# A decoder on one core: vector work of the next group's recurrence is placed anew beside the cross attention

## The chip, the cores and the metric

The kernel runs on one core of one Trainium2 chip. The metric is the device time of one execution in microseconds. The core's engines each run their own list of instructions and wait for one another by semaphores: PE (TensorE, matrix products), DVE (VectorE), ACT (ScalarE), POOL (GpSimd) and SP (SyncE, which only issues DMAs here). A profile shows also PEld, the loads of PE's weights.

## The reference, cut to what matters

Two decoder layers, each of three blocks with a layer norm behind it, on 8 sequences of 256 tokens with width 128, and a context of 512 tokens for each. The two blocks that the change touches:

```python
def wkv(time_decay, time_first, k, v):          # block 1, the recurrence
    w = -jnp.exp(time_decay)
    u = time_first
    def step(carry, kv):
        p, q, o = carry
        kt, vt = kv
        no = jnp.maximum(o, u + kt)
        A = jnp.exp(o - no)
        Bc = jnp.exp(u + kt - no)
        out = (A * p + Bc * vt) / (A * q + Bc)
        no2 = jnp.maximum(o + w, kt)
        A2 = jnp.exp(o + w - no2)
        B2 = jnp.exp(kt - no2)
        return ((A2 * p + B2 * vt, A2 * q + B2, no2), out)
...
k = (h * att_mix_k + sx * (1.0 - att_mix_k)) @ att_wk     # sx: h, one token earlier
v = (h * att_mix_v + sx * (1.0 - att_mix_v)) @ att_wv
r = jax.nn.sigmoid((h * att_mix_r + sx * (1.0 - att_mix_r)) @ att_wr)
...
Q, K, V = _proj(x, Wq, bq), _proj(ctx, Wk, bk), _proj(ctx, Wv, bv)   # block 5, 16 heads of 64
attn = softmax(Q @ K.T / sqrt(64))
out = (attn @ V) @ Wo.T
```

The others are a gated attention over tokens and context, a mixture of 8 experts with one chosen, a sparse causal attention with 16 heads, and a mixture of 8 experts with two chosen. All of it is in float32.

## The kernel before, in words

The batch is worked in four groups of two sequences (512 tokens, four tiles of 128). The order of all work is written out by hand, engine by engine; there is no scheduler. The recurrence of the first group stands in a prologue. That of each later group is spread over the group before it (`more` or `more_groups` true): its first part stands in the cross attention, its second in the mixture behind it. In the last group nothing is added, so its cross attention is bare.

The cross attention (functions named `cross_attention`) goes through 8 pairs of heads, j = 0 to 7. In each pair, for tiles t = 0 to 3, PE turns the probabilities of tile t (`turn_probs`, line 890, 16 transposes; called T0 to T3 below), computes the scores of the tile two further on (`scores`, line 872), and behind t = 1 and t = 3 multiplies with the values (`values`, line 908; called V0 and V1). Behind T3 stand the output projection of the pair before (`project_out`, line 917) and the query projection of the pair after next (`project_q`, line 747; not in pair 6, as there are only 8). DVE takes the maximum of each row of scores (`row_max`, line 1911, two for each tile, one per head), copies one of the two turned banks (`turned`, line 1916) and adds the projected products (`add_pair`, line 1920, eight operations). ACT does the exponentials (`exps`, line 1280), copies the other turned bank (line 1085), the context (`keep_context`) and the queries (line 1274).

What holds the work together are these waits:
- T1, T2 and T3 wait until both copies of the turn before are done; V0 and V1 wait for both copies of the turn just ahead of them (`turned_read`).
- T0 of pair j waits until `add_pair(j-2)` is done (`wo_added`), as both use banks 4 and 5; `add_pair(j-2)` stands near the end of pair j-1 on DVE.
- A turn waits for the exponentials of its tile, those for the row maximum of their head.

In between stand the steps for the next group: on DVE in `beside_values(j)`, in the middle of pair j, between the fourth maximum and the copy of T2; on PE in `beside_scores`; on ACT in `pair(j)`; POOL has its own list and follows by semaphores. Before the change: pair 1 moments, pair 2 norm and turn, then the difference of neighbouring tokens (POOL, line 1458), pair 3 key mix and key projection, pair 4 running maximum and value projection, pair 5 the maximum with the own term (`rec_first_max`), pair 6 the key sum and the receptance projection (behind `project_out`), pair 7 the value sum. POOL makes the arguments of all four exponentials (`ex[0]` to `ex[3]`), and ACT adds the decay and the first-term vector as its bias.

Of the kernel before, what the change touches and what calls it, by code (L numbers as in the profile page):

```python
# [8 lines left out]
ALU = mybir.AluOpType  # L9
# [50 lines left out]
def decoder_kernel(  # L60
# [10 lines left out]
    with ExitStack() as stack:  # L71
# [239 lines left out]
        wkv_arg, wkv_exp, change_ready = semaphore("wkv_arg"), semaphore("wkv_exp"), semaphore("change_ready")  # L311
# [154 lines left out]
        def _(pe):  # L466
# [394 lines left out]
            def cross_attention(it, more_groups=True):  # L861
# [68 lines left out]
                def beside_scores(j, t):  # L930
# [6 lines left out]
                    if t == 2 and j in (3, 4) and more_groups:  # L937
                        queries_read(j + 1)
                        rec_project(it + 1, j - 3, 7)
# [10 lines left out]
                    if t == 3 and j == 6 and more_groups:  # L950
                        queries_read(7)
                        rec_project(it + 1, 2, 7)
# [130 lines left out]
        def _(act):  # L1083
# [39 lines left out]
            def rec_exp(n, i):  # L1123
                act.wait_ge(wkv_arg, n * 4 + i + 1)
                if i in (0, 3):
                    shift = decay_w[:, 0:1] if i == 0 else col(R_FIRST)
                    act.activation(ex[i][:, :, :], ex[i][:, :, :], ACT.Exp, bias=shift).then_inc(wkv_exp, 1)
                else:
                    act.activation(ex[i][:, :, :], ex[i][:, :, :], ACT.Exp).then_inc(wkv_exp, 1)
# [141 lines left out]
            def cross_attention(it, more_groups=True):  # L1271
# [16 lines left out]
                def pair(j):  # L1288
                    for t in range(TT):
# [21 lines left out]
                        if t in (1, 2) and j in (5, 6) and more_groups:  # L1311
                            rec_exp(it + 1, 2 * (j - 5) + t - 1)
# [81 lines left out]
        def _(pool):  # L1394
# [61 lines left out]
            def rec_token_change(n):  # L1456
                pool.wait_ge(hT_ready, n * 2 + 1)
                pool.tensor_tensor(dT[:, :, :], hT[:, :, 1:SEQ + 1], hT[:, :, 0:SEQ], ALU.subtract)\
                    .then_inc(change_ready, 1)
                pool.drain()  # L1460

            def rec_value_mix():
# [5 lines left out]
            def rec_key_differences(n):  # L1468
                pool.wait_ge(o_max_ready, n + 1)
                pool.tensor_tensor(ex[0][:, :, :], o_max[:, :, 0:SEQ], o_max[:, :, 1:SEQ + 1], ALU.subtract)\  # L1470
                    .then_inc(wkv_arg, 1)
                pool.tensor_tensor(ex[1][:, :, :], kS[:, :, :], o_max[:, :, 1:SEQ + 1], ALU.subtract)\
                    .then_inc(wkv_arg, 1)

            def rec_own_differences(n):
                pool.wait_ge(o_new_ready, n + 1)
                pool.tensor_tensor(ex[2][:, :, :], o_max[:, :, 0:SEQ], o_new[:, :, :], ALU.subtract)\
                    .then_inc(wkv_arg, 1)
                pool.tensor_tensor(ex[3][:, :, :], kS[:, :, :], o_new[:, :, :], ALU.subtract)\
                    .then_inc(wkv_arg, 1)  # L1480
# [22 lines left out]
            def group(it, more=True):  # L1503
# [26 lines left out]
                if more:  # L1530
                    rec_rstd(it + 1, 1)
                    rec_token_change(it + 1)
                    rec_value_mix()
                    rec_key_differences(it + 1)
                    rec_weighted_values(it + 1)
                    rec_own_differences(it + 1)
# [37 lines left out]
        def _(dve):  # L1574
# [66 lines left out]
            def rec_key_mix(n):  # L1641
                dve.wait_ge(change_ready, n + 1)
# [12 lines left out]

            def rec_first_max():
# [5 lines left out]

            def rec_differences():
                for dst, a, b in ((ex[0], o_max[:, :, 0:SEQ], o_max[:, :, 1:SEQ + 1]),
                                  (ex[1], kS[:, :, :], o_max[:, :, 1:SEQ + 1]),
                                  (ex[2], o_max[:, :, 0:SEQ], o_new[:, :, :]),
                                  (ex[3], kS[:, :, :], o_new[:, :, :])):
                    dve.tensor_tensor(dst[:, :, :], a, b, ALU.subtract).then_inc(wkv_arg, 1)
# [59 lines left out]
            def recurrent(n):  # L1728

                dve.wait_ge(hT_ready, n * 2 + 1)  # L1730
                token_change()
                dve.drain().then_inc(change_ready, 1)
# [3 lines left out]
                dve.drain()  # L1736
                rec_first_max()
# [386 lines left out]
```

## Time and profile before

| | us |
|---|---|
| median of 3 runs | 1212.65 |
| lowest and highest | 1212.64, 1213.25 |
| the profiled execution | 1212.65 |
| its span | 1210.9 |
| PE busy (share of the span) | 1083.6 (89%) |
| PEld busy | 714.9 (59%) |
| DVE busy | 736.4 (61%) |
| ACT busy | 707.4 (58%) |
| POOL busy | 184.4 (15%) |

Busy time is a sum over all stages; where an engine is 60% busy overall it can still be what a stage waits for. The groups repeat: the cross attention of the first group starts near 195, that of the last, bare one near 1069. The rows further down are read as follows: a timeline's row merges instructions of one line that follow each other, and a wait in brackets behind it gives the idle time of the engine ahead of the row and what ended it. Times are from the start of the span. The names in rows are those of the memory a tile lies in: `arena` holds the probabilities and turned probabilities of the cross attention, `big` the four exponentials' arguments, `X` also the sum X1.

### The profile page before, as it was taken

The page shows a single profiled execution, that of the slowest core. Times are in us where ns is not written, and L with a number is a line of the kernel's source. Part 1 is how long each engine was busy: PE and PEld are TensorE (multiplying, and loading weights), DVE is VectorE, ACT ScalarE, POOL GpSimd, SP SyncE. Part 2 cuts the span into 40 slices and gives each one's busy share as a digit, 9 for nine tenths or more (in the row PEclk, how much of TensorE's full clock was granted, in tenths as well). Part 3 has the DMA queues.
Part 4 walks back from the last instruction along what each step waited for, and adds up shares of the span by engine and source line. Part 5 has one row for each costly group of instructions (what it writes and reads, how often), then busy time and mean ns, then how long its engine had stood idle before and what let it go on. Part 6 is the DMA issues. An engine that isn't in the chain of part 4 may idle for free.

```text
span 1210.9 us, 23834 instructions
## 1 busy us (share of the span) xinstructions
PE 1083.6 (89%) x8477; PEld 714.9 (59%) x8477; DVE 736.4 (61%) x2015; ACT 707.4 (58%) x1913; POOL 184.4 (15%) x299
## 2 busy tenths in 40 slices
PE   3789998998989998999798999899979999899957
PEld 1564684554765487455586458555567647745546
DVE  5642575888643265788754237588874417667861
ACT  3361496775654176778455238677755507777724
POOL 4320120212120022022111012020212002200000
PEclk9899999999899999999899999999989999999979
DMA  7400000000000000000000000000000000000000
GB/s 221 138 1 1 1 0 1 11 19 2 1 11 1 0 1 1 10 19 1 2 1 10 1 1 0 1 11 19 2 1 10 1 1 1 0 1 2 2 1 9
DMA packets 21061, 15.59 MB, mean 13 GB/s; under 512 B 871, under 2 KB 18644, under 8 KB 20956
## 3 DMA queue, kind: packets, MB, share of 16 engines
q1 hardware_dynamic: 20956, 14.24, 4.0%
q8 instruction: 59, 0.97, 0.3%
q14 instruction: 46, 0.38, 0.1%
HBM read 13.18 MB, written 1.05 MB: 12 GB/s over the span
## 4 chain that ended last, share of the span: by engine, by line
PE 50%; issue 32%; ACT 6%; DVE 5%; POOL 3%; POOLq 2%; DVEq 1%; SPq 1%; DMA 0%; ACTq 0%
PE ps L718 10%; PE ps L872 5%; PE ps L791 4%; PE ps L908 4%; PE ps L756 3%; PE ps L890 3%; PE ps L750 3%; PE ps L811 2%; PE ps L799 2%; PE ps L747 2%; POOL rstd L1443 2%; ACT arena L1280 2%; PE ps L917 1%; PE ps L731 1%; DVE nmax L1911 1%
## 5 line engine op out<-in xcount | busy, mean ns | idle before, releaser
L1085 ACT ACTIVATE arena<-ps 128x512 f32<-128x512 f32 (+2 forms) x336 | 170.3, 535 | 112.7 <-PE ps L890 56.4
L1911 DVE TENSOR_REDUCE nmax<-ps 128x1 f32<-128x512 f32 x256 | 163.9, 683 | 25.0 <-PE ps L872 24.5
L1280 ACT ACTIVATE arena<-ps,nmax 128x512 f32<-128x512 f32 x256 | 173.6, 685 | 7.9 <-DVE nmax L1911 4.8
L890 PEld LDWEIGHTS ps<-ident,arena 64*128 64x128 f32 x2048 | 76.5, 138 | 82.8 <-issue 42.2
L1916 DVE COPY arena<-ps 128x512 f32<-128x512 f32 x128 | 88.2, 689 | 61.0 <-PE ps L890 61.0
L718 PE MATMUL ps<-big,w1a 128*128 128x512 f32 x256 | 117.3, 603 | 0.0
L890 PE MATMUL ps<-ident,arena 64*128 64x64 f32 x2048 | 92.4, 228 | 11.9 <-ACT arena L1085 6.3
L1249 ACT ACTIVATE arena<-ps,snm 128x136 f32<-128x136 f32 x256 | 91.8, 375 | 5.6 <-DVE snm L1841 5.6
L1441 POOL TENSOR_TENSOR vare<-mv,eps_ln 128x2 f32<-128x2 f32 x64 | 13.5, 210 | 477.0 <-DVE mv L1588 476.4
L718 PEld LDWEIGHTS ps<-big,w1a 128*128 128x128 f32 x256 | 46.3, 189 | 57.5 <-issue 56.5
L1226 ACT ACTIVATE big<-ps 128x512 f32<-128x512 f32 x16 | 9.6, 597 | 116.1 <-PE ps L718 116.1
L791 PE MATMUL ps<-kT,arena 128*128 128x136 f32 x512 | 77.2, 279 | 0.0
L1808 DVE TENSOR_TENSOR big<-XT,ps 128x512 f32<-128x512 f32 x32 | 22.0, 687 | 90.4 <-PE ps L702 90.3
L1920 DVE SCALAR_TENSOR_TENSOR X<-ps,cross_inv,X 128x128 f32<-128x128 f32 x256 | 72.5, 342 | 3.3 <-issue 0.5
L791 PEld LDWEIGHTS ps<-kT,arena 128*128 128x128 f32 x512 | 68.8, 190 | 1.8
L756 PEld LDWEIGHTS ps<-xwT,ctxT 128*128 128x128 f32 x512 | 61.9, 192 | 9.6 <-issue 9.6
L750 PE MATMUL ps<-ctxT,xwT 128*128 128x512 f32 x128 | 65.5, 626 | 0.2 <-ACT ctxT L1085 0.2
L756 PE MATMUL ps<-xwT,ctxT 128*128 128x128 f32 x512 | 64.2, 276 | 0.0
L1519 POOL TENSOR_TENSOR arena<-V,pair_mask 128x512 f32<-128x512 f32 x32 | 34.4, 1076 | 132.1 <-PE ps L811 95.9
L1841 DVE TENSOR_REDUCE snm<-ps 128x4 f32<-128x544 f32 x64 | 46.4, 724 | 11.3 <-PE ps L791 8.4
L1249 ACT ACTIVATION_READ_ACCUMULATOR arena<-ps,snm 128x1 f32 x256 | 53.1, 207 | 0.0
L1443 POOL TENSOR_TENSOR rstd<-vare,neg_half 128x2 f32<-128x2 f32 x72 | 51.1, 710 | 10.2 <-issue 0.2
(354 smaller groups left out, 2113.0 us busy)
## 6 DMA issues: line engine op xcount, KB each, us to landing
ctx<-in_ctx_dram SPq DMA_DIRECT2D x4, 512.0 KB, 4.2
w1a<-in_L_ffn_W_dram SPq DMA_DIRECT2D x1, 2048.0 KB, 9.7
w1b<-in_L_ffn_W_dram SPq DMA_DIRECT2D x1, 2048.0 KB, 12.1
w2b<-in_L_ffn_W_dram SPq DMA_DIRECT2D x8, 256.0 KB, 6.8
X<-in_x_dram SPq DMA_DIRECT2D x4, 256.0 KB, 2.8
out_dram<-Y SPq DMA_DIRECT2D x4, 256.0 KB, 2.4
arena<-in_L_xattn_Wq_dram SPq DMA_DIRECT2D x1, 512.0 KB
arena<-in_L_xattn_Wk_dram SPq DMA_DIRECT2D x1, 512.0 KB
```

Source lines behind the costliest of these rows:

```text
L718: last = pe.matmul(bank(acc[h]), w1a[:, e, h * P:(h + 1) * P], XE[:, e % 2, :], start=(e == 0), stop=(e == E - 1))
L750: pe.matmul(bank(b), xwT[:, 1, j, :], ctxT[:, seq * CTX:(seq + 1) * CTX], start=True, stop=True)\
L756: last = pe.matmul(ps[:, b, k * P:(k + 1) * P], ctxT[:, c * P:(c + 1) * P], xwT[:, 2, j, :], start=True, stop=True)
L791: last = pe.matmul(ps[:, o, c:c + KW], qm[:, u, b * SEQ + tq * P:b * SEQ + (tq + 1) * P], kT[:, k0:k0 + KW], start=False, stop=(tq == QT - 1))
L890: last = pe.transpose(ps[:, 4 + u, o:o + DK], cprob[r, 2 * (t % 2) + h, k * P:(k + 1) * P], ident[r, r])
L1085: return act.activation(dst, src, ACT.Copy)
L1249: last = act.activation(SP_[:, u, t, :], ps[:, 2 * u + t // QT, c:c + KW], ACT.Exp, bias=snm[:, u, t:t + 1], accum_out=srs[:, u, t:t + 1])
L1280: act.activation(cprob[:, 2 * (t % 2) + h, :], bank(2 * (t % 2) + h), ACT.Exp, bias=nmax[:, s:s + 1], accum_out=rsum[:, j % 2, s:s + 1]).t ...
L1443: return pool.tensor_tensor(result[:, r], with_eps[:, r], neg_half[:, r], ALU.pow)
L1911: dve.tensor_reduce(nmax[:, s:s + 1], bank(s % 4), AX.X, ALU.max, negate=True)\
L1916: dve.tensor_copy(cprobT[:, 2 * (t % 2), :], bank(4)).then_inc(cT_even, 1)
L1920: last = dve.scalar_tensor_tensor(out=X1[:, t, :], in0=ps[:, b, t * D:(t + 1) * D], scalar=cross_inv[:, j % 2, 2 * t + h:2 * t + h + 1], i ...
```

## The change

- DVE takes two of the four arguments of the exponentials (`ex[0]` with the decay in it, `ex[3]` with the first-term vector in it) and the difference of neighbouring tokens from POOL. ACT's exponentials have no bias any more.
- On DVE `rec_decayed_max` stands in the middle of pair 5, `rec_first_max` behind pair 5's last reciprocal, `rec_own_key` in the middle of pair 6, `rec_key_sum` in the middle of pair 7, `rec_value_sum` in pair 7 behind the copy of T2.
- On ACT the exponentials 0 and 1 stand together at t = 3 of pair 5, 2 and 3 at t = 2 and t = 3 of pair 6 (before: t = 1 and 2 of pairs 5 and 6).
- On PE the receptance projection stands at t = 2 of pair 6, ahead of T3, not at t = 3.
- On DVE, in every pair of every group, both maxima of a tile stand behind the copy of the turn ahead of them, in tiles 0 and 1.
- POOL waits for the key mix of DVE before it makes the other two mixes.

DVE, first half of a pair of the cross attention (here pair 1), before; 1916 is the copy of a turned bank, 1911 a row maximum:

```order
L1916 COPY arena<-ps 128x512
L1910 REGISTER_ALU
L1911 TENSOR_REDUCE nmax<-ps 128x1
L1916 COPY arena<-ps 128x512
L1910 REGISTER_ALU
L1911 TENSOR_REDUCE nmax<-ps 128x1
L1910 REGISTER_ALU
L1911 TENSOR_REDUCE nmax<-ps 128x1
L1910 REGISTER_ALU
L1911 TENSOR_REDUCE nmax<-ps 128x1
```

The same place now; the lines are one lower (1915 and 1910):

```order
L1915 COPY arena<-ps 128x512
L1909 REGISTER_ALU
L1910 TENSOR_REDUCE nmax<-ps 128x1
L1909 REGISTER_ALU
L1910 TENSOR_REDUCE nmax<-ps 128x1
L1915 COPY arena<-ps 128x512
L1909 REGISTER_ALU
L1910 TENSOR_REDUCE nmax<-ps 128x1
L1909 REGISTER_ALU
L1910 TENSOR_REDUCE nmax<-ps 128x1
```

The second copy, that of T1, has moved behind the second maximum.

DVE at the end of pair 5 and the start of pair 6 in the first three groups, now (before, the copy followed the reciprocal directly); 1919 are the additions of `add_pair`, 1656 is `rec_first_max`:

```order
L1919 SCALAR_TENSOR_TENSOR X<-ps,cross_inv,X 128x128 x8
L1971 RECIPROCAL cross_inv<-rsum 128x8
L1656 SCALAR_TENSOR_TENSOR nTok<-nT,cols,o_max 128x256 x2
L1915 COPY arena<-ps 128x512
L1909 REGISTER_ALU
L1910 TENSOR_REDUCE nmax<-ps 128x1
```

Two operations of 256 columns have come between the reciprocal of pair 5 and the copy of T0 of pair 6.

PE in the second half of pair 6, before and now, as a difference (890 a turn, 872 scores, 917 the output projection, 548 the receptance projection, 908 V1):

```order
 L872 MATMUL ps<-arena 128x512 x2
-L890 MATMUL ps<-ident,arena 128x64 x16
-L872 MATMUL ps<-arena 128x512 x2
-L917 MATMUL ps<-xwT,arena 128x128 x8
 L548 MATMUL ps<-qpT,wr 128x512
+L890 MATMUL ps<-ident,arena 128x64 x16
+L872 MATMUL ps<-arena 128x512 x2
+L917 MATMUL ps<-xwT,arena 128x128 x8
 L908 MATMUL ps<-arena,kv_more 64x256 x8
```

The projection has moved from behind T3 to ahead of it.

The diff, cut to its core:

```diff
         mix_ready, kvr_ps, kvr_ready = semaphore("mix_ready"), semaphore("kvr_ps"), semaphore("kvr_ready")
-        wkv_arg, wkv_exp, change_ready = semaphore("wkv_arg"), semaphore("wkv_exp"), semaphore("change_ready")
+        wkv_arg, wkv_sub, wkv_exp = semaphore("wkv_arg"), semaphore("wkv_sub"), semaphore("wkv_exp")
         o_max_ready, o_new_ready = semaphore("o_max_ready"), semaphore("o_new_ready")
...
                         rec_turn(it + 1, 1, 7)
-                    if t == 2 and j in (3, 4) and more_groups:
+                    if t == 2 and j in (3, 4, 6) and more_groups:
                         queries_read(j + 1)
-                        rec_project(it + 1, j - 3, 7)
+                        rec_project(it + 1, (3, 4, 6).index(j), 7)
                     if t == 3 and 0 < j < PAIRS - 1:
...
                         project_q(it, j + 2, 7)
-                    if t == 3 and j == 6 and more_groups:
-                        queries_read(7)
-                        rec_project(it + 1, 2, 7)
 
...
             def rec_exp(n, i):
-                act.wait_ge(wkv_arg, n * 4 + i + 1)
                 if i in (0, 3):
-                    shift = decay_w[:, 0:1] if i == 0 else col(R_FIRST)
-                    act.activation(ex[i][:, :, :], ex[i][:, :, :], ACT.Exp, bias=shift).then_inc(wkv_exp, 1)
+                    act.wait_ge(wkv_arg, n * 2 + i // 3 + 1)
                 else:
-                    act.activation(ex[i][:, :, :], ex[i][:, :, :], ACT.Exp).then_inc(wkv_exp, 1)
+                    act.wait_ge(wkv_sub, n * 2 + i)
+                act.activation(ex[i][:, :, :], ex[i][:, :, :], ACT.Exp).then_inc(wkv_exp, 1)
 
             def rec_receptance(n, b):
...
                             rec_projected(it + 1, j - 3, 7)
-                        if t in (1, 2) and j in (5, 6) and more_groups:
-                            rec_exp(it + 1, 2 * (j - 5) + t - 1)
+                        if t == 3 and j == 5 and more_groups:
+                            rec_exp(it + 1, 0)
+                            rec_exp(it + 1, 1)
+                        if t >= 2 and j == 6 and more_groups:
+                            rec_exp(it + 1, t)
 
...
 
-            def rec_token_change(n):
-                pool.wait_ge(hT_ready, n * 2 + 1)
-                pool.tensor_tensor(dT[:, :, :], hT[:, :, 1:SEQ + 1], hT[:, :, 0:SEQ], ALU.subtract)\
-                    .then_inc(change_ready, 1)
-                pool.drain()
-
-            def rec_value_mix():
+            def rec_value_mix(n):
+                pool.wait_ge(mix_ready, n * 3 + 1)
                 for z, r in ((zv, R_MV), (zr, R_MR)):
...
 
-            def rec_key_differences(n):
+            def rec_key_difference(n):
                 pool.wait_ge(o_max_ready, n + 1)
-                pool.tensor_tensor(ex[0][:, :, :], o_max[:, :, 0:SEQ], o_max[:, :, 1:SEQ + 1], ALU.subtract)\
-                    .then_inc(wkv_arg, 1)
                 pool.tensor_tensor(ex[1][:, :, :], kS[:, :, :], o_max[:, :, 1:SEQ + 1], ALU.subtract)\
-                    .then_inc(wkv_arg, 1)
-
-            def rec_own_differences(n):
+                    .then_inc(wkv_sub, 1)
+
+            def rec_max_difference(n):
                 pool.wait_ge(o_new_ready, n + 1)
                 pool.tensor_tensor(ex[2][:, :, :], o_max[:, :, 0:SEQ], o_new[:, :, :], ALU.subtract)\
-                    .then_inc(wkv_arg, 1)
-                pool.tensor_tensor(ex[3][:, :, :], kS[:, :, :], o_new[:, :, :], ALU.subtract)\
-                    .then_inc(wkv_arg, 1)
+                    .then_inc(wkv_sub, 1)
 
             def rec_weighted_values(n):
...
                     rec_rstd(it + 1, 1)
-                    rec_token_change(it + 1)
-                    rec_value_mix()
-                    rec_key_differences(it + 1)
+                    rec_value_mix(it + 1)
+                    rec_key_difference(it + 1)
                     rec_weighted_values(it + 1)
-                    rec_own_differences(it + 1)
+                    rec_max_difference(it + 1)
                     rec_own_values(it + 1)
...
             def rec_key_mix(n):
-                dve.wait_ge(change_ready, n + 1)
+                dve.wait_ge(hT_ready, n * 2 + 1)
+                token_change()
                 token_shift(zk, R_MK, mix_ready)
...
             def rec_value_mix():
...
 
+            def rec_decayed_max():
+                for b in range(GROUP):
+                    last = dve.scalar_tensor_tensor(out=ex[0][:, b, :], in0=o_max[:, b, 0:SEQ],
+                                                    scalar=decay_w[:, 0:1], in1=o_max[:, b, 1:SEQ + 1],
+                                                    op0=ALU.add, op1=ALU.subtract)
+                last.then_inc(wkv_arg, 1)
+
             def rec_first_max():
...
 
+            def rec_own_key():
+                dve.scalar_tensor_tensor(out=ex[3][:, :, :], in0=kS[:, :, :], scalar=col(R_FIRST),
+                                         in1=o_new[:, :, :], op0=ALU.add, op1=ALU.subtract).then_inc(wkv_arg, 1)
+
             def rec_differences():
-                for dst, a, b in ((ex[0], o_max[:, :, 0:SEQ], o_max[:, :, 1:SEQ + 1]),
-                                  (ex[1], kS[:, :, :], o_max[:, :, 1:SEQ + 1]),
-                                  (ex[2], o_max[:, :, 0:SEQ], o_new[:, :, :]),
-                                  (ex[3], kS[:, :, :], o_new[:, :, :])):
-                    dve.tensor_tensor(dst[:, :, :], a, b, ALU.subtract).then_inc(wkv_arg, 1)
+                dve.tensor_tensor(ex[1][:, :, :], kS[:, :, :], o_max[:, :, 1:SEQ + 1], ALU.subtract)\
+                    .then_inc(wkv_sub, 1)
+                dve.tensor_tensor(ex[2][:, :, :], o_max[:, :, 0:SEQ], o_new[:, :, :], ALU.subtract)\
+                    .then_inc(wkv_sub, 1)
 
             def rec_key_sum(n):
...
             def recurrent(n):
 
-                dve.wait_ge(hT_ready, n * 2 + 1)
-                token_change()
-                dve.drain().then_inc(change_ready, 1)
                 rec_key_mix(n)
...
                 dve.drain()
+                rec_decayed_max()
                 rec_first_max()
...
                 rec_differences()
+                rec_own_key()
                 rec_key_sum(n)
...
                     if j == 4:
...
                     if j == 5:
-                        rec_first_max()
+                        rec_decayed_max()
                     if j == 6:
+                        rec_own_key()
+                    if j == 7:
                         rec_key_sum(it + 1)
-                    if j == 7:
-                        rec_value_sum(it + 1)
 
                 def pair(j):
-                    turned(j, 0)
-                    row_max_ahead(j, 0, 0)
-                    turned(j, 1)
-                    row_max_ahead(j, 0, 1)
-                    for h in range(2):
-                        row_max_ahead(j, 1, h)
+                    for t in range(QT):
+                        turned(j, t)
+                        for h in range(2):
+                            row_max_ahead(j, t, h)
                     beside_values(j)
...
                     row_max_ahead(j, 2, 0)
+                    if j == PAIRS - 1 and more_groups:
+                        rec_value_sum(it + 1)
                     turned(j, 3)
...
                     dve.drain()
+                    if j == 5 and more_groups:
+                        rec_first_max()
 
...
```

## Rows read from the trace of the kernel before

**Rows 1.** The page, part 4: the chain that ended last, shares of the span.

```profile
PE 50%; issue 32%; ACT 6%; DVE 5%; POOL 3%; POOLq 2%; DVEq 1%; SPq 1%; DMA 0%; ACTq 0%
```

**Rows 2.** Stretches: bounds, length, busy us of each engine, PE clock, DMA share, GB/s.

```profile
210.90:223.32 12.42, 12.17 (x132) 6.66 (x131) 10.98 (x29) 9.26 (x24) 1.73 (x4) 1.00 0.08 22
236.02:249.18 13.16, 13.16 (x134) 6.94 (x133) 10.75 (x24) 9.79 (x25) 1.18 (x1) 1.00 0.01 2
262.35:274.90 12.55, 12.18 (x132) 6.67 (x131) 10.77 (x24) 10.22 (x26) 3.74 (x3) 1.00 0.01 1
274.90:287.35 12.45, 12.17 (x132) 6.67 (x131) 11.04 (x24) 9.74 (x26) 1.27 (x1) 1.00 0.01 2
287.35:295.54 8.19, 7.86 (x114) 5.24 (x113) 6.40 (x12) 5.72 (x14) 2.01 (x2) 1.00 0.01 3
1090.12:1102.21 12.09, 12.09 (x132) 6.67 (x131) 9.91 (x22) 9.20 (x24) 0.00 (x0) 1.00 0.00 1
1138.63:1150.73 12.10, 11.06 (x131) 6.38 (x130) 9.92 (x22) 8.72 (x24) 0.00 (x0) 1.00 0.01 2
1150.73:1158.80 8.07, 7.74 (x113) 5.24 (x113) 5.33 (x10) 5.72 (x14) 0.00 (x0) 1.00 0.00 0
```

**Rows 3.** Timeline of PE, last group, pair 2: start, length, line, operation, count [idle before <-releaser].

```profile
1091.66 0.71 PE L890 MATMUL ps<-ident,arena 64*128 64x64 f32 x16
1092.18 1.11 PE L872 MATMUL ps<-qT,arena 64*128 64x512 f32 x4
1093.22 1.95 PE L908 MATMUL ps<-arena,kT 128*64 128x256 f32 x16
1095.10 0.71 PE L890 MATMUL ps<-ident,arena 64*128 64x64 f32 x16
...
1096.64 0.71 PE L890 MATMUL ps<-ident,arena 64*128 64x64 f32 x16
```

**Rows 4.** Timeline of DVE, last group, pair 2, same columns.

```profile
1090.87 0.69 DVE L1916 COPY arena<-ps 128x512 f32<-128x512 f32 x1 [0.74 <-PE ps L890]
1091.75 0.69 DVE L1911 TENSOR_REDUCE nmax<-ps 128x1 f32<-128x512 f32 x1 [0.19 <-PE ps L872]
1092.41 0.69 DVE L1916 COPY arena<-ps 128x512 f32<-128x512 f32 x1
1093.02 1.88 DVE L1911 TENSOR_REDUCE nmax<-ps 128x1 f32<-128x512 f32 x3
1095.85 0.69 DVE L1916 COPY arena<-ps 128x512 f32<-128x512 f32 x1 [0.96 <-PE ps L890]
```

**Rows 5.** Timeline, last group, end of pair 6, DVE and PE; first group, pair 3, PE.

```profile
1148.31 2.32 DVE L1920 SCALAR_TENSOR_TENSOR X<-ps,cross_inv,X 128x128 f32<-128x128 f32 x8
...
1150.73 0.72 PE L890 MATMUL ps<-ident,arena 64*128 64x64 f32 x16 [1.04 <-issue]
...
242.56 1.12 PE L548 MATMUL ps<-qT,wk 128*128 128x512 f32 x2
```

**Rows 6.** Timeline of DVE and POOL, prologue.

```profile
25.64 3.36 DVE L1673 TENSOR_TENSOR_SCAN q_den<-big 128x256 f32<-128x256 f32 x2
...
25.27 1.57 POOL L1484 TENSOR_TENSOR big<-big,V 128x512 f32<-128x512 f32 x1 [13.69 <-ACT big L1129]
```

**Rows 7.** Timeline of ACT and POOL, first group, pair 5 into pair 6.

```profile
269.33 0.65 ACT L1129 ACTIVATE big<-big 128x512 f32<-128x512 f32 x1
...
273.08 0.69 ACT L1274 ACTIVATE arena<-ps,bq_scaled 128x512 f32<-128x512 f32 x1 [0.90 <-PE ps L747]
...
275.65 0.60 ACT L1085 ACTIVATE arena<-ps 128x512 f32<-128x512 f32 x1 [0.54 <-PE ps L890]
...
270.06 1.27 POOL L1484 TENSOR_TENSOR big<-big,V 128x512 f32<-128x512 f32 x1 [12.75 <-ACT big L1129]
```

**Rows 8.** Lines 1623 and 1678: ns min/median/max, first and last start us, forms.

```profile
L1623 DVE SCALAR_TENSOR_TENSOR qT<-O,cols,hT x16: 471/477/674, 17.2 to 908.9; 128x256 f32<-128x256 f32 x16
...
L1678 DVE TENSOR_TENSOR_SCAN p_num<-big x8: 657/666/684, 28.9 to 872.2; 128x256 f32<-128x256 f32 x8
```

## The prediction

> **What bounds the kernel now.** I read the chain of waits first: it lies half on TensorE and a third in issue, with VectorE and ScalarE at 5 and 6% [rows 1]. So a change pays only where it moves TensorE. The edits all lie in the cross attention, whose eight pairs per group I cut into stretches at the start of each pair's first turn of tile 0 (T0) [rows 2]. The four turns of a pair are T0 to T3 (line 890), each 16 small matmuls; S is a tile's scores (line 872), V0 and V1 are the products with the values (line 908). Pair 7 is cut at V1's start.
>
> An undisturbed pair is pair 2 of the last group, which has no work for a next group in it: 12.09 us, TensorE busy for all of it [rows 2]. Busy is not the same as free of others. In the timelines of the two engines [rows 3, 4] V0 starts at 1093.22, when the scores end (1092.18 + 1.11 = 1093.29, overlapping by the usual 0.07) and also 0.11 after VectorE's copy of T1 ended (1092.41 + 0.69 = 1093.10). V0 waits for both copies of T1. TensorE and VectorE thus reach V0 at the same moment, with no slack on either side. The same holds at the pair's end: from T3 to the next T0 there are 5.57 us (1096.64 to 1102.21), and in pair 6 of the last group, where TensorE has one projection less, the pair is no shorter (12.10) and TensorE idles 1.04 before the next T0 [rows 2, 5]. What it waits for is the last of the eight additions of the products (1148.31 + 2.32 = 1150.63), since the next turns overwrite their bank. So T3 to T0 is set by VectorE at 5.57, whether or not TensorE has a projection there. Slack exists in one place only, VectorE's 0.96 before the copy of T2 [rows 4].
>
> In the first three groups pair 1 takes 12.42, pair 5 12.55 and pair 6 12.45 against that 12.09, and pair 7 takes 8.19 against 8.07: together 1.27 a group that a better placing could win back. Pair 3 at 13.16 is 1.07 longer for the extra projection of 1.12 [rows 2, 5].
>
> **The order of the row maxima, all pairs.** Before, VectorE does copy T0, maximum, copy T1, three maxima. Now it does copy T0, two maxima, copy T1, two maxima. The first maximum cannot start before 1091.75, as it waits for the scores [rows 4]. Maxima follow each other at 0.60 (three take 1.88), so the second starts at 1092.35 and copy T1 at 1092.95, not 1092.41: 0.54 later. Copy T1 ends at 1093.64, V0 starts 0.11 behind it at 1093.75, and with V0 moves T2. Nothing behind it has slack: T2 to T3 is turns and scores, T3 to T0 is the VectorE chain of 5.57. Price +0.54 for each of pairs 1 to 7 in all four groups. Pair 0 I take at nothing: in it T1 is late for ScalarE, and V0 stands behind the second query projection. The gain of the new order is that one exponential starts some 0.1 earlier, and T2 does not wait for it. In return VectorE's slack before T2's copy grows from 0.96 to 1.5.
>
> **Pairs 1 to 5, first three groups.** Pair 1: the moments of the next group run over the slack and cost 0.33 now; the slack grows by more than that, so 12.09 + 0.54 - 12.42 = +0.21. Pairs 2 and 4: +0.54 each; their own work is unchanged, and the running maximum of pair 4 (two scans of 0.67 [rows 8]) now fits. Pair 3: VectorE now also does the difference of neighbouring tokens that GpSimd did, about 0.69 by the copies of the same size, with two operations of 0.477 [rows 8] and a drain: about 1.7, over the slack by 0.1 to 0.2. That is covered by the first projection, which stands between T2 and T3 for 1.07; without that cover it would cost its 0.2. +0.54. GpSimd starts its two mixes later, but has over a pair until the second projection. Pair 5: the exponential that cost 0.46 leaves the first half; two additions of 0.477 take the slack: 12.63 - 12.55 = +0.08.
>
> **Pair 6.** Three things meet. (a) The first two exponentials now stand behind the last query copy, between it and the exponentials that T1 needs. The query copy started 1.82 before T0 (273.08 against 274.90); at 0.6 for the copy and each exponential (one lasts 0.65 [rows 7]) the second ends about when T0 starts. ScalarE's copy of T0, which had 0.54 to spare, comes some 0.6 late and T1 with it. That alone hides behind the late copy T1. (b) VectorE does the two additions for the first maximum (0.477 each) just when T0 starts, and GpSimd's product (1.27 alone) is released by the second exponential at the same moment. In the prologue two scans beside two such products took 3.36 instead of 1.33, and the product 1.57 [rows 6, 8]. If these two behave so, the first addition ends at 0.55, GpSimd holds the second until about 1.67, it ends at 2.07, copy T0 runs from 1.99 to 2.68 instead of 0.75 to 1.44, T1 starts at 2.76. Then two maxima, copy T1 to 4.47 and V0 at about 4.57 instead of 3.64: +0.93 on top of the +0.54. Bounds: 0 if they do not collide, 1.3 if both additions stand behind the product. (c) The third projection moves from between T3 and V1, where VectorE's 5.57 hid it (TensorE had 1.04 to spare there), to between T2 and T3, where it adds 1.07. So 12.09 + 0.54 + 0.93 + 1.07 = 14.63, against 12.45: +2.18. The last two exponentials and the own key term now cost nothing: they fall into time in which ScalarE waits for T3 and VectorE has its slack.
>
> The Trainium skill bears on (b): SBUF — State Buffer, "Who interferes with whom", says that a VectorE instruction with two SBUF inputs contends with a GpSimd instruction that reads SBUF, and the second to issue blocks fully. By it the additions collide as the scans did, and the sum is as I have it. If only scans did, it would be 2.8 lower.
>
> **Pair 7.** The key sum fits the slack. The value sum now follows copy T2: its two scans push copy T3 from 2.29 after T2's start (1.54 + 0.75) to 0.75 + 0.61 + 2 x 0.60 = 2.56: +0.27. 8.07 + 0.54 + 0.27 - 8.19 = +0.69. GpSimd's numerator then starts about 2 later, but still ends before the norm that follows.
>
> **Prologue.** VectorE has two operations of 256 columns more and a drain less, and scans and GpSimd products collide as before. Between -0.1 and +0.6; I take +0.3, nearest to half of one operation of 0.69.
>
> **Sum.** A group: 0.21 + 3 x 0.54 + 0.08 + 2.18 + 0.69 = 4.78. Three: 14.3. Last group: 7 x 0.54 = 3.8. Prologue 0.3. Together +18.4. The profiled execution took 1212.65, which is the median of the runs, so 1231.0.
>
> **Rivals.** First, no collision in pair 6: 3 x 0.93 = 2.8 less, 1228.2. For it: additions with a scalar are not scans, and a shift of about a microsecond would part them. Against: both are released within 0.1 of each other.
>
> Second, V0 does not in fact wait for the copy (the releases are inferred, and the row of V0 names none): all 0.54 fall away. Pair 1 gains 0.33, pair 5 0.46, pair 6 loses 1.64, pair 7 loses 0.15; +1.0 a group, +0.3, so 1216.0. Against: 0.11 between end of copy and V0 is the usual distance, as copy T0 (ends 1091.56) and T1 (1091.66) show.
>
> Third, on the other side: the slack wins. If the new waits together stay under 1.27 a group, the exponentials and vector work taken out of the first halves decide, pairs 1, 5, 6 and 7 all fall to the undisturbed length, and it is 3 x 1.27 = 3.8 faster: 1208.8. It needs V0 free, and in pair 6 the projection hidden at its new place too. For it: pairs 1, 5, 6 are measurably longer now. Against: the 1.04 idle in pair 6 shows that its old place was free.
>
> **Numbers.** My forecast 0.55, no collision 0.15, V0 free 0.15, slack wins 0.08; 0.07 is left for cases in between or beyond. 0.2% (2.4 us) is what a measurement of this kernel tells from none. Only the third rival is faster; a mixture of it and the second could be within 0.2%: 0.05. The range runs from between the first two rivals (1222) to 1236, where (b) costs 1.3 and small costs in pairs 3 and 5 are not hidden (+0.2 each) and the order costs 0.6.
>
> **What would show it.** Undisturbed pairs of the last group at 12.63 with copy T1 starting 1.2 after the first maximum instead of 0.66; a pair 6 near 14.6 in the first three groups, with an addition of over 1.5 us at its head, and T2 to T3 at 2.6; pair 7 at 8.9; pair 1 down to 12.6. If the last group's pairs stay at 12.09, the main term is wrong.

## The result, and the profile after

The changed kernel takes 1232.04 us (1230.74 to 1232.82, four runs) against 1212.95 for the kernel before (1212.64 to 1213.9, four runs): ratio 1.0158, 95% interval 1.0144 to 1.0173. It is 1.6% slower. Four more executions of the changed kernel took 1230.51 to 1235.17, and the profile below is of the one of 1235.17. The forecast was 1231.0 with a range of 1222 to 1236. What follows is where the time went, and which of the forecast's terms were mis-sized.

Part 4 of the page of the changed kernel, the line of [rows 1]:

```profile
PE 49%; issue 33%; DVE 7%; ACT 5%; POOL 3%; POOLq 1%; DVEq 1%; SPq 1%; DMA 0%; ACTq 0%
```

VectorE's share of the chain is 7%, where it was 5%, while TensorE's has not grown. The stretches of the changed kernel, cut as in [rows 2] (T0 to T0; pairs 1, 3, 5, 6 and 7 of the first group, then pairs 2 and 5 of the last, bare one). Columns as there: bounds, length, busy us of PE, PEld, DVE, ACT and POOL, PE clock, DMA share, GB/s:

```profile
213.65:226.30 12.65, 12.18 (x133) 6.88 (x132) 11.12 (x29) 9.22 (x25) 1.74 (x4) 1.00 0.08 22
239.52:253.20 13.68, 13.24 (x134) 7.14 (x133) 11.37 (x25) 9.71 (x25) 4.40 (x4) 1.00 0.01 2
266.89:279.51 12.62, 12.17 (x132) 6.88 (x131) 10.64 (x24) 9.12 (x24) 0.01 (x1) 1.00 0.01 1
279.51:294.02 14.51, 12.29 (x132) 6.85 (x131) 12.29 (x25) 10.58 (x28) 3.82 (x3) 1.00 0.01 2
294.02:302.82 8.80, 7.82 (x112) 5.45 (x113) 7.51 (x14) 5.64 (x14) 0.60 (x1) 1.00 0.01 3
1108.56:1121.18 12.62, 12.17 (x133) 6.88 (x131) 9.86 (x22) 9.12 (x25) 0.00 (x0) 1.00 0.00 1
1146.42:1159.03 12.61, 12.16 (x132) 6.86 (x131) 9.85 (x21) 9.12 (x25) 0.00 (x0) 1.00 0.01 3
```

The bare pair has grown from 12.09 to 12.62, and TensorE, busy for all of it before, now idles 0.45. The timeline of PE in pair 2 of the last group names the wait (compare [rows 3]):

```profile
1110.62 1.11 PE L872 MATMUL ps<-qT,arena 64*128 64x512 f32 x4
1112.18 1.95 PE L908 MATMUL ps<-arena,kT 128*64 128x256 f32 x16 [0.45 <-DVE arena L1915]
```

The timeline of DVE there (compare [rows 4]):

```profile
1109.31 0.69 DVE L1915 COPY arena<-ps 128x512 f32<-128x512 f32 x1 [0.74 <-PE ps L890]
1110.20 1.29 DVE L1910 TENSOR_REDUCE nmax<-ps 128x1 f32<-128x512 f32 x2 [0.19 <-PE ps L872]
1111.40 0.68 DVE L1915 COPY arena<-ps 128x512 f32<-128x512 f32 x1
1112.00 1.28 DVE L1910 TENSOR_REDUCE nmax<-ps 128x1 f32<-128x512 f32 x2
1114.82 0.69 DVE L1915 COPY arena<-ps 128x512 f32<-128x512 f32 x1 [1.54 <-PE ps L890]
```

V0 (line 908) begins 0.10 after the copy of T1 ends (1111.40 + 0.68), 3.62 behind T0 at 1108.56. The copy begins 1.20 after the first maximum instead of 0.66. The slack before the copy of T2 has grown from 0.96 to 1.54. So VectorE's waiting time has only been moved to another place in the pair, and TensorE pays for it, as the two experiments on the order below show.

The head of pair 6 in the first group, timelines of DVE, then POOL, then PE:

```profile
279.33 0.19 DVE L1971 RECIPROCAL cross_inv<-rsum 128x8 f32<-128x8 f32 x1
279.60 1.86 DVE L1656 SCALAR_TENSOR_TENSOR nTok<-nT,cols,o_max 128x256 f32<-128x256 f32 x2
281.38 0.68 DVE L1915 COPY arena<-ps 128x512 f32<-128x512 f32 x1
```

```profile
279.50 1.28 POOL L1474 TENSOR_TENSOR big<-big,V 128x512 f32<-128x512 f32 x1 [19.22 <-ACT big L1125]
```

```profile
279.51 0.71 PE L890 MATMUL ps<-ident,arena 64*128 64x64 f32 x16
280.03 1.10 PE L872 MATMUL ps<-kv_more,arena 64*128 64x512 f32 x4
282.16 0.71 PE L890 MATMUL ps<-ident,arena 64*128 64x64 f32 x16 [1.02 <-DVE arena L1915]
...
287.39 1.12 PE L548 MATMUL ps<-qpT,wr 128*128 128x512 f32 x2
288.44 0.71 PE L890 MATMUL ps<-ident,arena 64*128 64x64 f32 x16
```

The two operations of `rec_first_max` take 1.86 instead of about 0.87, beside a GpSimd product that keeps its 1.28. The first of them alone lasts 1.46, to 281.06. T1 waits 1.02 for the copy behind them, and V0 begins 4.44 behind T0 (in the `...` above):

```profile
283.95 1.95 PE L908 MATMUL ps<-arena,kv_more 128*64 128x256 f32 x16 [0.17 <-DVE arena L1915]
```

Further on, the receptance projection (line 548) stands between T2 and T3.

Summed from the T0 of pair 1 to the V1 of pair 7, the first group's cross attention takes 89.17 instead of 84.65, the last group's 84.32 instead of 80.79; all four 351.8 instead of 334.7. That is +17.1 of the 19.1 by which the medians differ.

### The profile page after: what moved, and what is told of

Same layout as the page of the kernel before. It is cut to its first block, busy times and chain, and to the rows that moved or that the text cites. A ratio compares the mean times of both kernels' runs of the same rounds, so it can differ in the third digit from the quotient of the medians.

```text
span 1233.4 us, 23840 instructions
## 1 busy us (share of the span) xinstructions
PE 1089.9 (88%) x8477; PEld 723.5 (59%) x8477; DVE 745.7 (60%) x2028; ACT 705.1 (57%) x1913; POOL 174.8 (14%) x290
## 4 chain that ended last, share of the span: by engine, by line
PE 49%; issue 33%; DVE 7%; ACT 5%; POOL 3%; POOLq 1%; DVEq 1%; SPq 1%; DMA 0%; ACTq 0%
PE ps L718 9%; PE ps L908 5%; PE ps L791 4%; PE ps L872 4%; PE ps L756 3%; PE ps L750 3%; PE ps L890 3%; PE ps L811 2%; PE ps L799 2%; POOL rstd L1442 2%; PE ps L747 2%; DVE nmax L1910 1%; PE ps L619 1%; PE ps L731 1%; ACT arena L1276 1%
```

## Experiments

Every kernel of the table has a profile, and each of the six variants was also timed against the kernel before. As the whole time varies by some us between executions (the last experiment takes up where), the verdicts rest on the pair lengths. The same pair of the same kernel repeated within 0.03 us in three profiles each of the kernel before and of the changed one. The sums are of pairs 1 to 7, cut as above, from one profile of each kernel.

| kernel | first group | last group | four groups | against before |
|---|---|---|---|---|
| before | 84.65 | 80.79 | 334.7 | |
| changed | 89.17 | 84.32 | 351.8 | +17.1 |
| order alone | 87.07 | 84.49 | 345.8 | +11.0 |
| all but the order | 86.25 | 80.67 | 339.4 | +4.7 |
| changed, projection back | 88.10 | 84.33 | 348.6 | +13.9 |
| changed, GpSimd's steps exchanged | 88.37 | 84.33 | 349.4 | +14.7 |
| before, exponentials moved | 83.98 | 80.79 | 332.7 | -2.0 |
| the same, moments parted | 83.62 | 80.60 | 331.4 | -3.3 |

**The order of the maxima alone**, put into the kernel before:

```diff
-                    turned(j, 0)
-                    row_max_ahead(j, 0, 0)
-                    turned(j, 1)
-                    row_max_ahead(j, 0, 1)
-                    for h in range(2):
-                        row_max_ahead(j, 1, h)
+                    for t in range(QT):
+                        turned(j, t)
+                        for h in range(2):
+                            row_max_ahead(j, t, h)
```

> The kernel before with one edit: in the first half of every pair both maxima of tile 0's scores stand ahead of the copy of T1. My theory (V0 waits for the copy of T1, everything behind it has no slack): bare pairs of the last group 12.62 us each instead of 12.09, V0 3.62 behind T0 instead of 3.10; in the first three groups pairs 1 to 6 at 12.65, 13.22, 13.69, 13.69, 12.62, 12.62 and pair 7 at 8.59, as the larger slack hides the exponentials and the moments. That is 2.4 a group, 7.3 for three, 3.5 for the last: +10.8, about 1223.8. Rival one, the order is harmless and the loss comes from the moved work: 1213. Rival two, the order makes the whole loss of 19: 1232.

Measured: 1227.82 us against 1215.13, ratio 1.0110 (1.0086 to 1.0134). Its stretches: pairs 1, 5, 6 and 7 of the first group, pair 2 of the last:

```profile
211.77:224.42 12.65, 12.18 (x132) 6.88 (x131) 11.11 (x29) 9.21 (x25) 1.73 (x4) 1.00 0.08 22
265.02:277.63 12.61, 12.16 (x132) 6.87 (x131) 10.64 (x24) 10.21 (x27) 3.72 (x3) 1.00 0.01 1
277.63:290.25 12.62, 12.17 (x132) 6.87 (x131) 11.04 (x24) 9.73 (x26) 1.27 (x1) 1.00 0.01 2
290.25:298.84 8.59, 7.82 (x114) 5.44 (x113) 6.45 (x12) 5.64 (x14) 2.45 (x2) 1.00 0.01 3
1100.34:1112.95 12.61, 12.17 (x132) 6.87 (x131) 9.85 (x22) 9.10 (x25) 0.00 (x0) 1.00 0.01 1
```

Every pair but one is at the forecast length, with or without work for the next group in it (the one is pair 3 of the last group, 12.78, on which more below): +11.0 against +10.8 expected. Here too TensorE waits ahead of V0 for the copy of T1, 0.44 in the last group's pair 2 (0.45 in the changed kernel). The order is the larger part of the loss. Both rivals fall: it is neither harmless nor the whole.

**All but the order**: the same edit undone in the changed kernel.

> The changed kernel with the old order of the maxima restored, all else as changed. My theory: last group as before (12.09 a pair); first three groups pairs 1 to 4 as before (12.43, 12.69, 13.17, 13.17), pair 5 down to 12.1 from 12.55, pair 6 about 14.25 (late copy of T0 1.1, projection 1.05), pair 7 about 8.7: +1.9 a group against before, +5.6, about 1218.5. If nothing but the order cost time: about 1211. If the order had no part: 1232.

Measured: 1223.07 us, ratio 1.0069 (1.0047 to 1.0092). Pairs 4 to 7 of the first group and pair 2 of the last:

```profile
251.76:264.93 13.17, 13.17 (x135) 6.94 (x134) 11.05 (x24) 9.80 (x26) 1.09 (x1) 1.00 0.14 41
264.93:277.02 12.09, 12.09 (x132) 6.67 (x131) 10.70 (x24) 9.20 (x24) 0.01 (x1) 1.00 0.00 1
277.02:291.29 14.27, 12.22 (x132) 6.64 (x131) 12.34 (x25) 10.69 (x28) 3.81 (x3) 1.00 0.01 2
291.29:299.70 8.41, 7.86 (x112) 5.24 (x113) 7.47 (x14) 5.72 (x14) 0.60 (x1) 1.00 0.01 3
1100.81:1112.91 12.10, 12.10 (x133) 6.67 (x131) 9.93 (x22) 9.19 (x25) 0.00 (x0) 1.00 0.01 1
```

Pairs without moved work are back at the old length (pair 3 of the last group even 0.15 below it), pair 5 gains 0.46, pair 6 loses 1.82. +4.7 against +5.6 expected; the miss is mainly pair 7, 8.41 and not 8.7. Its 0.34 over the bare 8.07 is the sum of two delays that the other profiles show one at a time: the 0.12 that scans in the middle of the pair cost before (8.19), and the 0.21 of the scans behind the copy of T2 (8.80 in the changed kernel, 8.59 in its bare group). By the whole time this kernel loses 7.9 us, more than its pairs do; what is outside the pairs is taken up in the last experiment. The two halves of the change come to 11.0 + 4.7 = 15.7, 1.4 short of 17.1. Pair 5 explains it: the order alone makes it 12.61, the moved work alone 12.09, both together 12.62. The 0.46 that the late exponential cost can be saved once only, by hiding it or by moving it, and in the changed kernel, where the order has hidden it, moving it brings nothing: 3 x 0.46 = 1.4.

**The projection back behind T3**, in the changed kernel:

```diff
-                    if t == 2 and j in (3, 4, 6) and more_groups:
+                    if t == 2 and j in (3, 4) and more_groups:
                         queries_read(j + 1)
-                        rec_project(it + 1, (3, 4, 6).index(j), 7)
+                        rec_project(it + 1, j - 3, 7)
...
+                    if t == 3 and j == 6 and more_groups:
+                        queries_read(7)
+                        rec_project(it + 1, 2, 7)
```

> The changed kernel with the receptance projection back behind T3 of pair 6. My theory (VectorE sets T3 to the next T0, so the old place is free and the new one costs its length): pair 6 at 13.45 instead of 14.51 in three groups, -3.2, about 1228.8, and nothing else moves. Rival, TensorE's own work sets the pair, so that the place is all the same: pair 6 stays at 14.5, 1232.

Measured: 1227.99 us, ratio 1.0112 (1.0089 to 1.0136). Pair 6 of the first group, then its PE timeline from T3 on:

```profile
278.55:291.97 13.42, 12.25 (x132) 6.86 (x131) 12.22 (x25) 10.58 (x28) 3.80 (x3) 1.00 0.01 2
```

```profile
286.40 0.71 PE L890 MATMUL ps<-ident,arena 64*128 64x64 f32 x16
...
288.99 1.12 PE L548 MATMUL ps<-qpT,wr 128*128 128x512 f32 x2
290.05 1.95 PE L908 MATMUL ps<-arena,kv_more 128*64 128x256 f32 x16
291.97 0.53 PE L890 MATMUL ps<-ident,arena 64*128 64x64 f32 x10
```

T3 to the next T0 is 5.57 with the projection in it (286.40 to 291.97) and was 5.58 without it in the changed kernel (288.44 to 294.02). The old place is free, the new one costs 1.09 here and 3.2 in all, as expected.

**GpSimd's steps exchanged**, in the changed kernel:

```diff
-                    rec_weighted_values(it + 1)
                     rec_max_difference(it + 1)
+                    rec_weighted_values(it + 1)
```

> The changed kernel with two steps of GpSimd exchanged: it makes the argument with the maximum (which waits for VectorE's first maximum) ahead of the weighted values, so that its product no longer runs beside VectorE's two additions at the head of pair 6. The exponentials stay where they are. My theory (the collision of the two engines costs 0.82 there): the two additions take about 0.87 together, V0 of pair 6 3.66 behind T0 instead of 4.44, pair 6 at 13.7 instead of 14.51, -2.4, about 1229.6. Rival, it is ScalarE's two exponentials ahead of its copy of T0 that make pair 6 late: V0 stays at 4.4, 1232. Second rival, the new place of the product now collides with another step: pair 6 gains and the next key sum or own key term loses as much.

Measured: 1231.24 us, ratio 1.0137 (1.0114 to 1.0160). The head of pair 6 in its first group, DVE, then POOL, then V0 on PE, and then pair 6 as a stretch:

```profile
279.06 0.88 DVE L1656 SCALAR_TENSOR_TENSOR nTok<-nT,cols,o_max 128x256 f32<-128x256 f32 x2
279.86 0.68 DVE L1915 COPY arena<-ps 128x512 f32<-128x512 f32 x1
```

```profile
280.02 1.27 POOL L1469 TENSOR_TENSOR big<-o_max,nTok 128x512 f32<-128x512 f32 x1 [20.29 <-DVE nTok L1656]
281.24 1.27 POOL L1474 TENSOR_TENSOR big<-big,V 128x512 f32<-128x512 f32 x1
```

```profile
282.60 1.95 PE L908 MATMUL ps<-arena,kv_more 128*64 128x256 f32 x16
```

```profile
278.97:292.67 13.70, 12.30 (x133) 6.86 (x132) 11.44 (x25) 10.57 (x28) 3.77 (x3) 1.00 0.01 2
```

The same two operations take 0.88 once no product runs beside them, pair 6 falls by 0.81 to 13.70, V0 stands 3.63 behind T0, and nothing is paid back (+14.7 against +17.1: 2.4). ScalarE's list is unchanged: its copy of T0 still comes 0.38 late (280.10, where 0.75 behind T0 would be 279.72) and T1 with it, but V0 does not. So the exponentials alone cost nothing here, and the collision is the cause. By the whole time this kernel is hardly to be told from the changed one (1231.24 against 1232.04): 2.4 lies within what the rest of the kernel varies.

**The kernel before, with its extra work placed better.** Two versions of the kernel before take up what the forecast had found there: 1.27 a group to be won.

```diff
+                        if t == 3 and j == 5 and more_groups:
+                            rec_exp(it + 1, 0)
                         if t == 3 and j + 2 < PAIRS:
                             queries(j + 2)
...
-                        if t in (1, 2) and j in (5, 6) and more_groups:
-                            rec_exp(it + 1, 2 * (j - 5) + t - 1)
+                        if t == 2 and j in (5, 6) and more_groups:
+                            rec_exp(it + 1, j - 4)
+                        if t == 3 and j == 6 and more_groups:
+                            rec_exp(it + 1, 3)
```

> The kernel before with only ScalarE's four exponentials moved: 1 at t = 2 of pair 5 (as before), 0 at t = 3 of pair 5 ahead of the query copy, where ScalarE idles 0.9; 2 at t = 2 and 3 at t = 3 of pair 6. VectorE, GpSimd and TensorE keep the old lists. My theory (in the old place an exponential in the first half makes ScalarE's copy of T2 late, and T3 with it; in the new places it falls into idle time, and no VectorE operation collides with GpSimd at the head of pair 6): pair 5 at 12.10 instead of 12.55, pair 6 at 12.2 instead of 12.45 (its key sum still runs 0.15 over VectorE's slack), all others as before: -0.7 a group, -2.0, with before at 1213 to 1215. Rival: the copies of ScalarE were not what held T3 and pairs 5 and 6 stay: no change. Second rival: exponential 0 makes the query copy late and pair 6 pays it back.

The second has beside it:

```diff
                     if j == 1:
-                        rec_first_moments(it + 1)
+                        rec_first_stats(it + 1)
...
                     dve.reciprocal(cross_inv[:, j % 2, :], rsum[:, j % 2, :])
                     dve.drain()
+                    if j == 1 and more_groups:
+                        rec_first_aggregates()
```

> As the run with the exponentials in idle time, and the next group's moments parted: the four statistics stay in the middle of pair 1, the four aggregates stand behind pair 1's reciprocal, where VectorE waits 0.75 for T0. My theory (the moments run 0.33 over VectorE's slack in pair 1): pair 1 at 12.10 instead of 12.43, -1.0 more, -3.0 in all against before. Rival: GpSimd's reciprocal roots now come too late for the norm in pair 2, which gets longer by what pair 1 gains: -2.0 as without it.

Measured over five rounds: 1214.05 against 1214.61, ratio 0.9997 (0.9987 to 1.0006), and 1214.04, ratio 0.9990 (0.9981 to 0.9999). Pairs 5 and 6 of the first, pair 1 of the second, and DVE at the end of that pair:

```profile
263.47:275.56 12.09, 12.09 (x132) 6.66 (x131) 10.70 (x24) 10.31 (x26) 2.03 (x2) 1.00 0.00 1
275.56:287.79 12.23, 12.19 (x134) 6.69 (x132) 11.06 (x24) 9.84 (x26) 2.98 (x3) 1.00 0.01 2
```

```profile
212.90:225.01 12.11, 12.11 (x132) 6.68 (x131) 10.67 (x25) 9.26 (x24) 0.00 (x0) 1.00 0.08 23
```

```profile
224.83 0.19 DVE L1987 RECIPROCAL cross_inv<-rsum 128x8 f32<-128x8 f32 x1
225.09 0.38 DVE L1650 BATCH_NORM_AGGREGATE mv<-bn 128x2 f32<-128x6 f32 x4
225.76 0.69 DVE L1931 COPY arena<-ps 128x512 f32<-128x512 f32 x1 [0.29 <-PE ps L890]
```

In the cross attention both do what was expected (-2.0 and -3.3, expected -2.0 and -3.0; 0.2 of the 3.3 are pair 3 of the last group, on which more below): the aggregates fit into the wait for T0 with 0.29 to spare, and pair 2 stays at 12.69. Of the whole time only the second shows anything, and it stands at the edge of the noise (a ratio of 0.9990 is 1.2 us, and the interval ends at 0.9999); the first shows nothing. Neither interval reaches the full gain of the pairs (their lower ends, 0.9987 and 0.9981, are 1.6 and 2.3 us). Which part of that gain is lost elsewhere and which lies in the scatter is open.

**What is left beside the cross attention.** In the two first profiles the spans differ by 22.5, 5.4 more than the pairs account for, of it 2.75 before pair 1 of the first group. Each of the two kernels was profiled twice more:

> The kernel before, profiled once more. The first pair-1 turn of the cross attention stood at 210.90 before and at 213.65 in the changed kernel, with TensorE at half clock for 6.8 and 17.1 us ahead of it. Theory A, this difference of 2.75 is no part of the change (the prologue's clock differs from one execution to the next): this look shows anything from 210.9 to 213.7. Theory B, the changed prologue causes it: 210.9 to 211.2 again.

> The changed kernel, profiled once more. Theory A: the first turn of pair 1 anywhere from 210.9 to 213.7. Theory B: 213.4 to 213.9 again. Under both the pairs are as in its first profile (12.65, 13.22, 13.68, 13.69, 12.62, 14.51, 8.80 and 84.3 for the last group).

> As the first repeat of the kernel before, with the same two theories; two repeats so that one odd execution does not decide.

> As the first repeat of the changed kernel, with the same two theories.

Measured: the kernel before 1216.95 and 1217.85, the changed one 1233.86 and 1233.36. (One execution more of the kernel before on that chip took 1212.27.) The first 50 us of the first profile of before, of its two repeats, and of the first profile of the changed kernel (the third column from the end is the granted clock of PE, as a mean):

```profile
0.00:50.00 50.00, 22.61 (x119) 16.77 (x119) 28.18 (x61) 18.21 (x38) 24.65 (x57) 0.93 0.73 217
```

```profile
0.00:50.00 50.00, 23.38 (x105) 18.00 (x106) 27.58 (x60) 17.11 (x36) 24.78 (x57) 0.83 0.73 217
```

```profile
0.00:50.00 50.00, 23.33 (x99) 17.20 (x100) 27.58 (x60) 16.39 (x35) 24.85 (x57) 0.83 0.73 217
```

```profile
0.00:50.00 50.00, 23.19 (x98) 16.70 (x99) 27.82 (x61) 16.12 (x35) 24.84 (x57) 0.84 0.73 217
```

With an unchanged prologue the repeats of before stand at the same clock as the changed kernel, and pair 1's T0 comes at 212.21 and 213.21 (210.90 in the first profile; 212.61 and 213.72 in the repeats of the changed kernel, 213.65 in its first). Theory B falls: with its prologue unchanged, the kernel before does not come at 210.9 to 211.2 again, and the first profile of it had caught an execution with the clock high for longer. Theory A holds for most of the 2.75, but not for all of it. In six profiles with the prologue of before (three of before, the order alone, the two with the exponentials moved) pair 1's T0 comes at 210.90 to 213.21, mean 212.2; in six with the changed prologue at 212.61 to 213.72, mean 213.2. The prologue's vector work, from the difference of neighbouring tokens to the start of the key sum, takes 9.30 or 9.31 in each of the first six and 9.46 or 9.47 in each of the others. So 0.16 are the change's own; whether more of the 1.0 between the means is, is open. The spans of the two repeats of before are 4.3 and 5.2 longer than that of its first profile, with pairs of the same length: 12.44 for pair 1, and 334.9 for all four groups.

```profile
212.21:224.65 12.44, 12.18 (x132) 6.67 (x131) 10.99 (x29) 9.26 (x25) 1.73 (x4) 1.00 0.08 22
```

The same twelve profiles tell what everything outside pairs 1 to 7 takes (the span less the pairs): 876.2 to 881.2, mean 879.4, in the first six (none of which has the moved vector work), and 877.5 to 881.7, mean 879.7, in the other six. The first profile of before is the lowest of the twelve. So no cost of the change outside the pairs stands out of a scatter of 5 us.

## Why the prediction came out, step by step

- **What bounds a pair.** Shown. The order alone, put in and taken out, moved V0 with the copy of T1. That T3 to T0 is VectorE's is shown by the projection (5.57 with it, 5.58 without) and by an accident: in pair 3 of the last group of before the eight additions took 2.47 instead of 2.32, with TensorE's and ScalarE's rows ahead of them placed as in kernels where that pair is 12.10 long, and the next T0 came 0.15 later (pair 12.25).
- **The order, +0.54 a pair.** 0.53 in the bare pairs: the copy moved from 2.29 to 2.84 behind T0. The sum for the last group was 3.8, measured 3.5, for two reasons. V0 came 0.52 and not 0.54 later, and pair 3 of the last group took 12.25 before, not 12.09. I had looked at pair 2 and taken it for all seven. Its extra 0.15 lies between the fourth and the fifth of the eight additions, which start 0.42 apart (1112.66 and 1113.08) and not 0.26, with no wait on another engine shown. It is there in all three profiles of before, with the order alone (12.78) and with the exponentials moved, and in none of the others; why is open.
- **Pair 0 at nothing, pairs 1 to 5.** Pair 0 is 13.80 long in both kernels. The others: +0.22, three times +0.52, and +0.07, against +0.21, three times +0.54 and +0.08. (The forecast's signs say of pair 1 "down to 12.6"; its own sum has it go up, from 12.42 to 12.63, and it came to 12.65.) The larger slack hid the moments, as worked out. The token difference was forecast to run 0.1 to 0.2 over it, covered by the projection; in fact it fits: the copy of T2 in pair 3 starts 0.75 behind T2 (245.77 and 245.02), as in a bare pair. That the larger slack would also have hidden the exponentials, so that moving them brings nothing beside the new order, was in the numbers (12.63 either way) but not said.
- **Pair 6, +2.18.** Measured +2.06. The mis-sized step is (b), the collision: +0.82, forecast +0.93. Its mechanism is the one given, its course another. GpSimd's product started first (279.50, right at T0, ScalarE's second exponential having started 0.52 behind the first and not 0.6), held both operations until 280.78, and they ran one behind the other until 281.46. I had put the first ahead of the product, and for both behind it I had allowed 1.3, which was too much. The sign that I named, an addition of over 1.5 us, was missed by a little: the first lasted 1.46. Step (c) is 1.09, forecast 1.07. Step (a), the late ScalarE copy, costs nothing by itself, as forecast, though it comes 0.38 late and not 0.6: with the collision gone V0 stands at 3.63.
- **The rule of the Trainium skill** (SBUF — State Buffer, "Who interferes with whom") was that an operation of VectorE with two SBUF inputs contends with a GpSimd instruction that reads SBUF, and the second to issue blocks. The trace agrees, here for an operation with a scalar: 1.86 for the two beside the product and 0.88 alone, while the product, first to issue, kept its 1.28.
- **Pair 7, +0.69.** Measured +0.61: the order made 0.52 of it and not 0.54, and the scans behind the copy of T2 pushed V1 by 0.21, not 0.27 (8.80 against the 8.59 of the bare group). In the changed kernel copy, two scans and copy follow each other at 300.27, 300.88 and 302.06, 1.18 for the two scans where I had put 1.20. The key sum fitted, as forecast: it ended 0.36 before the first of these rows.
- **Prologue, +0.3.** Measured +0.16, from 9.31 to 9.47: inside the bounds (-0.1 to +0.6) and about half of what I took. (In the two first profiles that work ended 0.10 earlier than before, but it had also started 0.26 earlier, at 16.07 and not 16.33.)
- **The sum.** The pairs were forecast at +18.1 and came to +17.1; the medians differ by 19.1. So the 1231.0 is nearer to 1232.04 than its parts deserve: the pairs were 1.0 too high, and about 2 outside of them were in no term. That these two nearly cancel is luck. The forecast was added to 1212.65, one of the shortest executions of the kernel before on record; in the later comparisons its median was 1215.13 and 1214.61. The twelve profiles put the part outside the pairs at 0.3 more with the moved work, within a scatter of 5 us; how much of the 2, beyond the 0.16 of the prologue, is the change's own is open.

## What to carry to other kernels

Slack that stands on one side of an operation is not slack of the engine: before two steps are exchanged, look at which of them another engine waits for at that moment, and whether the time won on the other side is waited for by anyone. An engine with 60% busy time was the limit twice in each pair here, and a step of the busiest engine was free in one place and cost nearly its full length (1.09 of 1.12) 2.6 us earlier. Where a few us are to be shown in a kernel whose whole time varies as here, compare the lengths of repeated stretches, which here agreed within 0.03 us, and not the whole time, which varied by over 5 us for the unchanged kernel.

## What the runs showed of the hardware that I had not expected

- In both collisions of this case a VectorE operation with two SBUF inputs and a GpSimd product took turns by whole operations, and the one that started first kept its own length. The product took 1.28 as the first in pair 6 of the changed kernel, but 1.57 in the prologue of the kernel before [rows 6], where VectorE's last subtraction was still running when it started at 25.27 (timeline of DVE below). From there the ends alternate: subtraction 25.72, product 26.84, scan 27.40, product 28.45, scan 29.00.

```profile
25.03 0.69 DVE L1668 TENSOR_TENSOR big<-nT,nTok 128x512 f32<-128x512 f32 x1
```

- One and the same kernel had PE at a mean granted clock of 0.93 or of 0.83 over the first 50 us, between the levels of 2.4 and 1.2 GHz. It took from 1212.27 to 1217.85 us, with its pairs at full clock (1.00) and of one length.
